# Layer-norm hats as 64-column operations with per-partition mean and deviation

## The chip, the cores and the metric

The kernel runs on the eight cores of one Trainium2 chip. Each core takes an eighth of the batch: 256 of the 2,048 users. Nothing is exchanged between cores. The metric is the device time of the slowest core in microseconds (us), from one launch.

## The reference

A two-block recommender with sequences of 64 tokens and 64 features. The tokens are looked up, a position is added, and masked tokens are zeroed. Each block normalises twice; at the end the last token of each user is multiplied with a table of 25,000 items.

```python
seq = (item_emb[input_ids] + pos_emb[None]) * mask
for i in range(2):
    x = q = _layernorm(seq, ln1_g[i], ln1_b[i])       # first norm
    x = _mha(q, seq, Wq[i], bq[i], Wk[i], bk[i], Wv[i], bv[i]) + q
    res = x = _layernorm(x, ln2_g[i], ln2_b[i])       # second norm
    x = relu(x @ W1[i] + b1[i]) @ W2[i] + b2[i] + res
    seq = x * mask
return _layernorm(seq, lnf_g, lnf_b)[:, -1, :] @ out_item_emb.T
```

`_layernorm` is `(x - mean) * rsqrt(var + 0.001) * g + b` over the 64 features of a token. The part before gain and bias, `(x - mean) * rsqrt(...)`, is called the hat here. Gain and bias are applied later, by ScalarE.

## The kernel before, in words

A core holds 16,384 tokens in 128 tiles of 128 tokens (partitions, two users' sequences) by 64 features. Eight such tiles (512 columns) are worked on together and called a lane; there are four lanes and four passes, so 16 times eight tiles. The first block runs on all tokens. The second block is only needed for the last token of each user and is done as a "row part" (names with `rs`, `rows`, `done`) with one row per user.

The order of work is written out by hand in `all_halves`. Each call of a half works on two lanes: `first` is the front of the block for two lanes (first norm, queries, keys, scores, softmax), `second` is the back of it for the two lanes of the half before (attention output, second norm, the two dense layers), so that one half holds the front of one pair and the back of the other. Some halves have also `rows=` (scores of the row part) or `done=` (its output). The last halves carry the end of the row part and slices of the table product. PE, ScalarE (ACT) and VectorE (DVE) have each a list of the same halves in the same order (`half_pe`, `half_act`, `half_dve`) and meet through semaphores; the engines' queues are in order. In the profile the first halves are those whose first-norm statistics end at about 48, 80, 113, 146, 179, 212, 246 and 277 us. A half with the back of the last pair only starts at about 313.

POOL (GpSimd) runs a loop of its own: for each of the 128 tiles of a core, gather the 128 token rows by an indirect DMA (L1076), and four tiles later add the position (L1084) and multiply by the mask (L1086). VectorE and PE wait for `seq_made` of the lane they take.

First norm, on VectorE (`first_norm`): `bn_stats` for each of the eight tiles of both lanes (L830), then a chain of 13 operations on 16 columns for both lanes at once (`CHAIN`, `norm_step`, L778 to L812), which gives twice the mean (`sum`) and one over the deviation (`rstd`). Then for each lane one operation of 512 columns subtracts half of `sum` (L840, `cen1`), and one multiplies by `rstd` (L846, `hat1`); both take the per-token value as a broadcast second tensor. The flag of empty keys (`kflag`, L842) stands between them. PE transposes the hat (L431) for ScalarE, which applies gain and bias.

Second norm: PE transposes the sum of attention and query back into PSUM (`xtok`), `bn_stats` reads that (L850), the same chain runs again, interleaved with the query mask of the other pair (`query_mask`, with the wait for PE's query sums at L874) and, in halves with `rows=`, with small operations of the row part. Then `center` (L859, reading PSUM) for both lanes, in halves with `rows=` the operation that makes `G2B` (L985, waiting for PE's L658), then `scale` (L864) for both lanes. PE waits for `G2B` with four matmuls (L662), and VectorE's `flag2` operation (L996) waits for these. PE's transposes of the second hat come behind L662.

Of the kernel before, what the change touches and what calls it, by code (L numbers as in the profile page):

```python
# [12 lines left out]
WIDE = 2  # L13
# [17 lines left out]
CHAIN = ("sum", "diff", "m2", "spread", "var64", "seed", "half", "times", "newton", "e1", "e2", "poly", "rstd")  # L31
def norm_steps(k):
    return [(name + k,) for name in CHAIN]
def recommender(nc, ids, item_emb, pos_emb, wqT, wkT, wv, w1, w2, cols, rows, out_emb, const, out):
# [28 lines left out]
    with ctx:  # L63
# [57 lines left out]
        def S2N(u, n):  # L121
# [19 lines left out]
              ("sum", "diff", "m2", "rho", "tmp", "rstd")}  # L141
# [58 lines left out]
        dve_steps = (each("cen1", "hat1") + [("qs",), ("qsr",), ("qtok",)] + [("qrow", k) for k in range(4)]  # L200
                     + [(name, v) for v in range(WIDE) for name in ("max", "shift")]
                     + [(name, v) for v in range(WIDE) for name in ("den", "rden", "rq", "prob")]
                     + each("res1", "bn2") + each("cen2", "hat2", "seq2") + [("last", 0), ("last", 1)])
# [3 lines left out]
        DZ = [Steps(dve_z[g], norm_steps("") + [("kflag",)]) for g in GR]  # L207
        DY = [Steps(dve_y[g], norm_steps("")) for g in GR]
# [605 lines left out]
        def half_dve(dve, first=None, second=None, rows=None, done=None, end=None, slices={}, table=((), ())):  # L814
# [12 lines left out]
            def token_stats(v, u):  # L827
# [3 lines left out]
                m.then_inc(dve_b[g], 1)  # L831
            def first_norm():
# [3 lines left out]
                for name in CHAIN:  # L836
                    norm_step(dve, name, {q: sz[q][:, mine, 1, :] for q in sz}, lambda i: bn[:, mine, 1, :, i],
                              dve_z[g], lambda step: DZ[g].at(n, step))
                for v, u in lanes:
                    nc.vector.scalar_tensor_tensor(out=XN[u][:], in0=bc(sz["sum"][:, u, 1, :]), scalar=-0.5, in1=SEQ(n, u),  # L840
                                                   op0=ALU.mult, op1=ALU.add).then_inc(dve_g[g], 1)
                nc.vector.tensor_scalar(kflag[g][:, 0:WIDE, 0:TILES], sz["sum"][:, mine, 1, :], 0.0, None, ALU.is_equal).then_inc(dve_z[g], 1)  # L842
                for v, u in lanes:
                    dve.wait_ge(dve_z[g], DZ[g].at(n, "rstd"))
                    dve.wait_ge(dve_g[g], DL[g].at(n, "cen1", v))
                    nc.vector.tensor_tensor(XN[u][:], XN[u][:], bc(sz["rstd"][:, u, 1, :]), ALU.mult).then_inc(dve_g[g], 1)  # L846
# [11 lines left out]
            def center(v, u):  # L858
                nc.vector.scalar_tensor_tensor(out=XN[u][:], in0=bc(sz["sum"][:, u, 0, :]), scalar=-0.5,  # L859
                                               in1=pl[u][:].rearrange("p (t f) -> p t f", f=D),  # L860
# [306 lines left out]
```

## Time and profile before

| | |
|---|---|
| runs | 434.58, 434.93, 438.3 us; median 434.93 |
| profiled execution | 433.63 us, span 431.8 us (core 6), the eight cores 421.0 to 431.8 us |
| granted TensorE clock of core 6 | 0.873 |
| PE busy | 301.0 us, 70% of the span, 2154 matmuls |
| VectorE busy | 269.8 us, 62%, 1049 instructions |
| POOL busy | 234.7 us, 54%, 414 instructions |
| ScalarE busy | 166.3 us, 39% |
| HBM written | 25.60 MB, 50 stores of 500 KB |

A row of a timeline gives the start in us from the span's start, the time taken in us, the engine, the line of the kernel, the operation, the tile written and those read, the shapes, and how many instructions are merged in the row. In brackets stands how long the engine had been idle and what ended that. Durations of neighbouring VectorE instructions overlap a little, so what an instruction costs is read from start to start. "The page" is the summary of the profile.

### The profile page before, as it was taken

The numbers are of one execution on the slowest core, as the hardware profiler recorded it, in microseconds if no ns is written. First come the engines' busy times: TensorE is split into PE (matmuls) and PEld (weight loads), VectorE is DVE, ScalarE is ACT, GpSimd is POOL, SyncE is SP. The second block draws the span as 40 slices with busy tenths as digits, with TensorE's granted clock in tenths as the row PEclk, the third lists the DMA queues.
The fourth block names the chain that finished last, engine by engine and source line by source line (L and its number), as shares of the span: only waits on it lengthen the run. The fifth ranks groups of instructions, "written<-read, shape, count | busy, mean of one in ns | idle before, by whom it ended". The sixth has DMA issues, their size and how long they took to land.

```text
span 431.8 us, 6481 instructions; the slowest of 8 cores (421.0 to 431.8 us)
## 1 busy us (share of the span) xinstructions
PE 301.0 (70%) x2154; PEld 197.4 (46%) x2174; DVE 269.8 (62%) x1049; ACT 166.3 (39%) x296; POOL 234.7 (54%) x414
## 2 busy tenths in 40 slices
PE   0024295597698579778679789879866967999770
PEld 0013274474574455656547468556453512534210
DVE  7451517569668687988796986985876131335440
ACT  1003133344535534533422722630613734466440
POOL 5888888888888888888888788300000000000000
PEclk9998578699899999998869988986895976899995
DMA  5136103102100000000000000000000464389997
GB/s 147 22 105 202 52 6 101 49 11 55 52 6 16 4 5 6 5 6 5 4 4 5 7 4 6 2 1 2 0 2 0 175 241 172 137 326 352 345 351 278
DMA packets 16375, 35.27 MB, mean 82 GB/s; under 512 B 6448, under 2 KB 8225, under 8 KB 16214
## 3 DMA queue, kind: packets, MB, share of 16 engines
q1 hardware_dynamic: 10176, 26.32, 17.0%
q10 hardware_dynamic: 2070, 7.52, 5.4%
q0 software_dynamic: 4096, 1.03, 1.5%
q8 instruction: 17, 0.28, 0.3%
q14 instruction: 16, 0.13, 0.1%
HBM read 12.42 MB, written 25.60 MB: 88 GB/s over the span
## 4 chain that ended last, share of the span: by engine, by line
POOL 41%; PE 22%; DVE 18%; issue 8%; DMA 6%; SPq 2%; ACT 1%; POOLq 0%; DVEq 0%
POOL s_tokens L1076 25%; POOL s_tokens L1084 8%; POOL s_tokens L1086 8%; PE pl L515 5%; DMA out_scores<-s_outs 4%; PE po L515 3%; PE pl L431 3%; SPq L1063 2%; PE pl L610 2%; DMA s_fill_row<-in_item_emb 1%; PE pl L619 1%; DVE s_bn L830 1%; PE pm L627 1%; DVE s_S L900 1%; DVE s_st_den L891 1%
## 5 line engine op out<-in xcount | busy, mean ns | idle before, releaser
L1076 POOL DMA_INDIRECT s_tokens<-in_item_emb,s_idx_all x128 | 138.1, 1079 | 25.2 <-DVE s_tokens L360 4.7
L431 PE MATMUL pl<-s_ident,s_work 128*128 128x128 f32 x192 | 31.3, 303 | 29.2 <-DVE s_work L846 16.0
L1086 POOL TENSOR_TENSOR s_tokens<-s_tokens,s_kept_all 128x64 f32<-128x64 f32 x128 | 44.7, 349 | 10.0
L1084 POOL TENSOR_TENSOR s_tokens<-s_tokens,s_pos 128x64 f32<-128x64 f32 x128 | 46.9, 366 | 3.4
L515 PE MATMUL pl<-s_embT,s_hid 64*128 64x500 f32 x120 | 41.7, 660 | 2.9 <-ACT s_outs L526 2.8
L431 PEld LDWEIGHTS pl<-s_ident,s_work 128*128 128x128 f32 x192 | 23.4, 154 | 37.4 <-issue 19.8
L830 DVE BATCH_NORM_STATS2 s_bn<-s_tokens 128x6 f32<-128x64 f32 x128 | 17.4, 210 | 33.3 <-POOL s_tokens L1086 33.2
L526 ACT ACTIVATE s_outs<-pl 128x500 f32<-128x500 f32 x43 | 25.6, 633 | 23.5 <-PE pl L515 10.1
L515 PE MATMUL po<-s_embT,s_hid 64*128 64x500 f32 x80 | 29.7, 683 | 1.9 <-ACT s_outs L526 1.9
L431 PE MATMUL pl<-s_ident,s_tokens 128*128 128x128 f32 x64 | 10.8, 306 | 23.9 <-POOL s_tokens L1086 21.7
L750 ACT ACTIVATE s_work<-pl,s_col 128x512 f32<-128x512 f32 x16 | 11.8, 775 | 39.5 <-PE pl L431 39.4
L724 ACT ACTIVATE s_work<-pl,s_col 128x512 f32<-128x512 f32 x16 | 12.0, 777 | 35.8 <-PE pl L431 35.7
L298 PE MATMUL po<-s_ident,s_outs 128*128 128x128 f32 (+1 forms) x100 | 17.9, 335 | 9.3 <-DMA s_outs<-in_out_emb 8.3
L307 ACT ACTIVATE s_embT<-po 128x512 f32<-128x512 f32 (+1 forms) x25 | 14.1, 586 | 26.0 <-PE po L298 25.9
L515 PEld LDWEIGHTS pl<-s_embT,s_hid 64*128 64x128 f32 x120 | 14.0, 197 | 21.0 <-ACT s_outs L526 12.5
L526 ACT ACTIVATE s_outs<-po 128x500 f32<-128x500 f32 x32 | 18.6, 634 | 10.6 <-PE po L515 4.6
L639 PE MATMUL pl<-s_work 64*64 64x64 f32 x512 | 21.9, 246 | 0.0
L707 ACT ACTIVATE s_BLK<-pl 64x512 f32<-64x512 f32 x32 | 18.9, 590 | 5.0 <-PE pl L431 4.5
L850 DVE BATCH_NORM_STATS2 s_bn<-pl 128x6 f32<-128x64 f32 x128 | 19.1, 214 | 2.2 <-PE pl L431 2.2
L639 PEld LDWEIGHTS pl<-s_work 64*64 64x64 f32 x512 | 19.5, 157 | 1.9 <-issue 0.6
L298 PEld LDWEIGHTS po<-s_ident,s_outs 128*128 128x128 f32 (+1 forms) x100 | 14.4, 175 | 11.4 <-issue 10.9
L431 PEld LDWEIGHTS pl<-s_ident,s_tokens 128*128 128x128 f32 x64 | 8.0, 156 | 25.4 <-POOL s_tokens L1086 16.2
(218 smaller groups left out, 641.8 us busy)
## 6 DMA issues: line engine op xcount, KB each, us to landing
out_scores<-s_outs SPq DMA_DIRECT2D x50, 500.0 KB, 5.7
s_outs<-in_out_emb ACTq DMA_DIRECT2D x12, 512.0 KB, 4.6
s_tokens<-in_item_emb,s_idx_all POOLq DMA_INDIRECT x128, 2.5
s_S<-in_const ACTq DMA_DIRECT2D x1, 1025.0 KB, 7.8
s_work<-in_ids SPq DMA_DIRECT2D x16, 4.0 KB
s_last_i<-in_ids SPq DMA_DIRECT2D x8, 0.1 KB
s_outs<-in_out_emb ACTq DMA_DIRECT2D x1, 106.0 KB
s_S<-in_rows SPq DMA_DIRECT2D x1, 96.0 KB
```

Source lines behind the costliest of these rows:

```text
L298: m = nc.tensor.transpose(po[r % 2][:, a * P:a * P + n], raw[load % RAWS][0:n, at:at + 2, :].rearrange("p a f -> p (a f)"), ident[0:n, 0:n])
L307: nc.scalar.activation(embT[:, at:at + n * items // 2].rearrange("q (p a) -> q p a", a=items // 2)[:, :, EL * e:EL * e + EL], po[r % 2][:, ...
L431: m = nc.tensor.transpose(bank[:, x * P:(x + 1) * P], flat(tile, x * P, (x + 1) * P), ident[:])
L515: nc.tensor.matmul(banks[b][:, 0:NSL], hid[at, c * P:(c + 1) * P], embT[at, j * NSL:(j + 1) * NSL], start=True, stop=True).then_inc(produc ...
L526: m = nc.scalar.activation(to, banks[b][:, 0:NSL], ACT.Copy)
L639: m = nc.tensor.matmul(pl[u][h, k * S:(k + 1) * S], G[v][h, k * S:(k + 1) * S], KT[u][h, k * S:(k + 1) * S], start=False, stop=(k == TILES ...
L707: nc.scalar.activation(BLK[v][h, :, h], pl[u][h, :].rearrange("p (k i) -> p k i", i=S), ACT.Copy).then_inc(act_g[g2], 1)
L830: m = nc.vector.bn_stats(bn[:, u, 1, t, :], SEQ(n, u)[:, t, :])
L850: m = nc.vector.bn_stats(bn[:, u, 0, t, :], pl[u][:, t * D:(t + 1) * D])
L1076: nc.gpsimd.indirect_dma_start(out=tokens[:, q, t, :], out_offset=None, in_=item_emb, in_offset=bass.IndirectOffsetOnAxis(ap=idx_all[:, i: ...
L1084: nc.gpsimd.tensor_tensor(here, here, pos[:].unsqueeze(1).broadcast_to([P, PER, D]), ALU.add).then_inc(pos_added, 1)
L1086: nc.gpsimd.tensor_tensor(here, here, bc(kept_all[:, j * PER:(j + 1) * PER]), ALU.mult).then_inc(seq_made, 1)
```

## The change

Both norms make the hat tile by tile: one operation of 64 columns subtracts the mean and multiplies by `rstd`, both read as one value per partition. The centring steps `cen1` and `cen2` with their semaphore counts are gone. One operation on 16 columns halves `sum` into a new tile `mean`, behind `m2` in the chain. The `kflag` operation moves from between the two steps to the same place in the chain. The first hats wait for `rstd` of the chain, as do the second ones. In halves with a row part the operation that makes `G2B` now comes behind the whole second hat. The norms of the end (`end_norm`) stay as they were.

```diff
 CHAIN = ("sum", "diff", "m2", "spread", "var64", "seed", "half", "times", "newton", "e1", "e2", "poly", "rstd")
+def with_mean(*more):
+    return [(name,) for name in CHAIN[:3] + ("mean",) + more + CHAIN[3:]]
...
+            def mean_of(lanes_of, kind, sem, steps, m):
+                dve.wait_ge(sem, steps.at(m, "sum"))
+                nc.vector.tensor_scalar(sz["mean"][:, lanes_of, kind, :], sz["sum"][:, lanes_of, kind, :], 0.5, None, ALU.mult).then_inc(sem, 1)
+            def hat_tiles(u, kind, of):
+                for t in range(TILES):
+                    m = nc.vector.tensor_scalar(XN[u][:, t, :], of(t), sz["mean"][:, u, kind, t:t + 1], sz["rstd"][:, u, kind, t:t + 1],
+                                                ALU.subtract, ALU.mult)
+                return m
             def first_norm():
...
+                    if name == "m2":
+                        mean_of(mine, 1, dve_z[g], DZ[g], n)
+                        nc.vector.tensor_scalar(kflag[g][:, 0:WIDE, 0:TILES], sz["sum"][:, mine, 1, :], 0.0, None, ALU.is_equal).then_inc(dve_z[g], 1)
+                dve.wait_ge(dve_z[g], DZ[g].at(n, "rstd"))
                 for v, u in lanes:
-                    nc.vector.scalar_tensor_tensor(out=XN[u][:], in0=bc(sz["sum"][:, u, 1, :]), scalar=-0.5, in1=SEQ(n, u),
-                                                   op0=ALU.mult, op1=ALU.add).then_inc(dve_g[g], 1)
-                nc.vector.tensor_scalar(kflag[g][:, 0:WIDE, 0:TILES], sz["sum"][:, mine, 1, :], 0.0, None, ALU.is_equal).then_inc(dve_z[g], 1)
-                for v, u in lanes:
-                    dve.wait_ge(dve_z[g], DZ[g].at(n, "rstd"))
-                    dve.wait_ge(dve_g[g], DL[g].at(n, "cen1", v))
-                    nc.vector.tensor_tensor(XN[u][:], XN[u][:], bc(sz["rstd"][:, u, 1, :]), ALU.mult).then_inc(dve_g[g], 1)
+                    hat_tiles(u, 1, lambda t: SEQ(n, u)[:, t, :]).then_inc(dve_g[g], 1)
...
-            def center(v, u):
-                nc.vector.scalar_tensor_tensor(out=XN[u][:], in0=bc(sz["sum"][:, u, 0, :]), scalar=-0.5,
-                                               in1=pl[u][:].rearrange("p (t f) -> p t f", f=D),
-                                               op0=ALU.mult, op1=ALU.add).then_inc(dve_g[g2], 1)
-            def scale(v, u):
-                dve.wait_ge(dve_g[g2], DL[g2].at(n2, "cen2", v))
-                nc.vector.tensor_tensor(XN[u][:], XN[u][:], bc(sz["rstd"][:, u, 0, :]), ALU.mult).then_inc(dve_g[g2], 1)
+            def second_hat(v, u):
+                dve.wait_ge(dve_y[g2], DY[g2].at(n2, "rstd"))
+                hat_tiles(u, 0, lambda t: pl[u][:, t * D:(t + 1) * D]).then_inc(dve_g[g2], 1)
...
+                    if name == "m2":
+                        mean_of(mine2, 0, dve_y[g2], DY[g2], n2)
...
             if second is not None:
-                center(*lanes2[0])
-                center(*lanes2[1])
+                second_hat(*lanes2[0])
+                second_hat(*lanes2[1])
             if rows is not None:
                 dve.wait_ge(pe_row, PR.at(rows, "g2"))
                 nc.vector.scalar_tensor_tensor(out=G2B[:, :, 0:16], ...
-            if second is not None:
-                scale(*lanes2[0])
-                scale(*lanes2[1])
```

## Rows read from the trace of the kernel before

**Rows 1.** The page: the chain that ended last, shares of the span by line.
```profile
POOL s_tokens L1076 25%; POOL s_tokens L1084 8%; POOL s_tokens L1086 8%; PE pl L515 5%; DMA out_scores<-s_outs 4%; PE po L515 3%; PE pl L431 3%; SPq L1063 2%; PE pl L610 2%; DMA s_fill_row<-in_item_emb 1%; PE pl L619 1%; DVE s_bn L830 1%; PE pm L627 1%; DVE s_S L900 1%; DVE s_st_den L891 1%
```
**Rows 2.** Timeline of VectorE: first-norm statistics (start, us, what, idle before).
```profile
112.87 1.11 DVE L830 BATCH_NORM_STATS2 s_bn<-s_tokens 128x6 f32<-128x64 f32 x8 [3.27 <-POOL s_tokens L1086]
...
146.08 1.11 DVE L830 BATCH_NORM_STATS2 s_bn<-s_tokens 128x6 f32<-128x64 f32 x8 [3.27 <-POOL s_tokens L1086]
...
179.35 2.11 DVE L830 BATCH_NORM_STATS2 s_bn<-s_tokens 128x6 f32<-128x64 f32 x16
...
212.27 1.11 DVE L830 BATCH_NORM_STATS2 s_bn<-s_tokens 128x6 f32<-128x64 f32 x8 [2.49 <-POOL s_tokens L1086]
...
276.74 2.12 DVE L830 BATCH_NORM_STATS2 s_bn<-s_tokens 128x6 f32<-128x64 f32 x16
```
**Rows 3.** Timeline of VectorE: the first hats of the half at 277.
```profile
281.09 0.17 DVE L812 SCALAR_TENSOR_TENSOR s_sz_rstd<-s_sz_tmp,s_sz_rho 128x16 f32<-128x16 f32 x1
281.18 1.28 DVE L840 SCALAR_TENSOR_TENSOR s_work<-s_sz_sum,s_tokens 128x512 f32<-128x512 f32 x2
...
282.46 1.28 DVE L846 TENSOR_TENSOR s_work<-s_work,s_sz_rstd 128x512 f32<-128x512 f32 x2
283.67 0.14 DVE L922 COPY s_last_now<-s_last_all 128x1 f32<-128x1 f32 x1
```
**Rows 4.** Timeline of VectorE: the second hats of the half at 246.
```profile
266.02 1.28 DVE L859 SCALAR_TENSOR_TENSOR s_work<-s_sz_sum,pl 128x512 f32<-128x512 f32 x2
...
268.55 0.68 DVE L867 TENSOR_REDUCE s_st_max<-pl 128x8 f32<-128x512 f32 x1
```
**Rows 5.** Timeline of VectorE: statistics from PSUM; the pair with one per-partition scalar.
```profile
256.68 2.20 DVE L850 BATCH_NORM_STATS2 s_bn<-pl 128x6 f32<-128x64 f32 x16 [0.84 <-PE pl L431]
...
274.89 1.40 DVE L900 SCALAR_TENSOR_TENSOR s_S<-pl,s_col,s_work 128x512 f32<-128x512 f32 x2
```
**Rows 6.** Timeline of VectorE: the row part's hat at 158.89 and 289.72.
```profile
158.89 0.48 DVE L967 TENSOR_SCALAR s_rhat<-s_XLM,s_rs_mean,s_rs_rstd 128x64 f32<-128x64 f32 x1
...
289.72 0.31 DVE L967 TENSOR_SCALAR s_rhat<-s_XLM,s_rs_mean,s_rs_rstd 128x64 f32<-128x64 f32 x1
289.94 0.17 DVE L788 SCALAR_TENSOR_TENSOR s_sz_m<-s_sz_m,s_sz_diff 128x16 f32<-128x16 f32 x1
```
**Rows 7.** Waits, whole span: total us, times, longest us.
```profile
DVE s_st_qs L874 <- PE pm L627: 28.1, 8, 9.0
```
**Rows 8.** Timeline of VectorE: second hats and flag in the halves with a row part.
```profile
164.26 1.28 DVE L859 SCALAR_TENSOR_TENSOR s_work<-s_sz_sum,pl 128x512 f32<-128x512 f32 x2
167.49 0.28 DVE L985 SCALAR_TENSOR_TENSOR s_G2B<-pm,s_cbias,s_abrow 128x64 f32<-128x64 f32 x1 [1.95 <-PE pm L658]
...
168.99 0.68 DVE L996 SCALAR_TENSOR_TENSOR s_flag<-pr,s_idflag 128x512 bf16<-128x512 f32 x1
...
233.35 1.28 DVE L859 SCALAR_TENSOR_TENSOR s_work<-s_sz_sum,pl 128x512 f32<-128x512 f32 x2
...
236.07 0.68 DVE L996 SCALAR_TENSOR_TENSOR s_flag<-pr,s_idflag 128x512 bf16<-128x512 f32 x1
...
295.96 1.28 DVE L859 SCALAR_TENSOR_TENSOR s_work<-s_sz_sum,pl 128x512 f32<-128x512 f32 x2
...
301.61 0.69 DVE L996 SCALAR_TENSOR_TENSOR s_flag<-pr,s_idflag 128x512 bf16<-128x512 f32 x1 [0.86 <-PE pr L662]
```
**Rows 9.** Timeline of PE: the matmuls that wait for G2B.
```profile
234.88 1.06 PE L662 MATMUL pr<-s_S,s_G2B 128*32 128x512 f32 x8 [0.41 <-DVE s_G2B L985]
...
299.61 1.93 PE L662 MATMUL pr<-s_S,s_G2B 128*32 128x512 f32 x8 [0.38 <-DVE s_G2B L985]
```
**Rows 10.** Timeline of POOL: gathers beside and behind the first hats of one half.
```profile
183.14 1.04 POOL L1076 DMA_INDIRECT s_tokens<-in_item_emb,s_idx_all  x1
...
188.15 1.04 POOL L1076 DMA_INDIRECT s_tokens<-in_item_emb,s_idx_all  x1
...
190.07 1.04 POOL L1076 DMA_INDIRECT s_tokens<-in_item_emb,s_idx_all  x1
```

More of the change, by code:

```diff
@@ L140, in recommender @@
         sz = {k: sb("sz_" + k, [P, LANES, 2, TILES]) for k in
-              ("sum", "diff", "m2", "rho", "tmp", "rstd")}
+              ("sum", "diff", "m2", "rho", "tmp", "rstd", "mean")}
         st = {k: sb("st_" + k, [P, LANES, TILES]) for k in
@@ L199, in recommender @@
         pe_row = sem("pe_row")
-        dve_steps = (each("cen1", "hat1") + [("qs",), ("qsr",), ("qtok",)] + [("qrow", k) for k in range(4)]
+        dve_steps = (each("hat1") + [("qs",), ("qsr",), ("qtok",)] + [("qrow", k) for k in range(4)]
                      + [(name, v) for v in range(WIDE) for name in ("max", "shift")]
                      + [(name, v) for v in range(WIDE) for name in ("den", "rden", "rq", "prob")]
-                     + each("res1", "bn2") + each("cen2", "hat2", "seq2") + [("last", 0), ("last", 1)])
+                     + each("res1", "bn2") + each("hat2", "seq2") + [("last", 0), ("last", 1)])
         act_steps = (each("keyT", "qT") + [("kflagT",)] + each("g")
@@ L206, in recommender @@
         pe_steps = each("keyT", "hatT") + [("kflagT",)] + each("g", "v") + [("qs",)] + each("s", "pT", "pv", "xtok", "yT", "h", "o", "s2N")
-        DZ = [Steps(dve_z[g], norm_steps("") + [("kflag",)]) for g in GR]
-        DY = [Steps(dve_y[g], norm_steps("")) for g in GR]
+        DZ = [Steps(dve_z[g], with_mean("kflag")) for g in GR]
+        DY = [Steps(dve_y[g], with_mean()) for g in GR]
         DL = [Steps(dve_g[g], dve_steps) for g in GR]
```

## The prediction, made before the changed kernel was run

> **What bounds the kernel now.** I read the chain of work that ended last first, by line [rows 1]: POOL's gather and its two operations on each tile hold 41% of the span, the products with the table and the stores 14%, everything else is in small parts. That says "POOL", but the chain is an average over stages. So I went to VectorE's timeline and looked at each first statistics instruction (L830): only that one waits for POOL [rows 2]. I name the halves by when it runs. At 112.87 and 146.08 the second lane's statistics waited 3.27 us each for POOL, with VectorE idle. At 179.35 all 16 ran in one go, with no wait. At 212.27 there is a wait of 2.49 us, at 276.74 none. So POOL sets the pace up to 146, from there VectorE and PE in turn do, with one slack of 2.49 us left. From 313 on there is one half with a second norm only, and then no changed code: the products with the table and the stores (L515 and out_scores in rows 1). Their first step needs the last half's results, so what arrives late there ends late.
>
> **What one half pays now.** First norm, half at 277, where POOL is done [rows 3]: the two centrings start at 281.18, the two scalings at 282.46, the next work at 283.67: 2.49 us, of which about 0.08 is the kflag operation between them (1.28 for the first pair and its follower against 1.21 for the second), so 2.41 for two lanes. A 512-column operation thus costs 0.60 us from start to start. Second norm, half at 246 [rows 4]: 266.02 to 268.55, 2.53 us with POOL beside it; 4 x 0.60 = 2.4 undisturbed.
>
> **What a tile costs after.** 16 operations of 64 columns replace each four of 512. No row shows a run of such operations with two scalars read per partition. The nearest for a run is bn_stats over the same PSUM tiles: 16 in 2.20 us, at most 0.138 a piece, with no such scalar [rows 5]. The nearest for the form is L967, the same subtract-and-multiply with mean and rstd per partition on an SBUF tile of 64: it takes 0.31 us, and the next instruction starts 0.22 after it [rows 6]. What a scalar costs I take from L900: the pair with one per-partition scalar takes 1.40 us, the pair L859 without one 1.28 [rows 4, 5]; a pair holds one start-to-start gap and one duration, so 0.06 each, though the first's 512 columns could have hidden the reading. So the scalars are read in series. First norm (SBUF): 0.22 each, 16 x 0.22 = 3.5 us. Second norm (PSUM): 0.138 + 2 x 0.06 = 0.25, 16 x 0.25 = 4.0 us. Bounds: below, 0.13 a piece as if the scalars were free (2.1 us for 16); above, the whole duration without overlap, 0.31 and for PSUM 0.35 (5.0 and 5.6 us). I take 0.22 and 0.25 because the row of the same form says it.
>
> The Trainium skill, Vector Engine (DVE) Microarchitecture Reference, "Measured stream behaviour on trn2", gives about 75 ns per instruction plus 1.04 ns per column after overlap; at 512 columns that is 0.61 us, and the trace agrees. By it a tile would cost 0.142 us from PSUM, and the sum over the kernel would be close to nothing.
>
> **Part by part, per half.**
> - First hats: 3.5 against 2.41, +1.1. They now wait for rstd, which starts at 281.09 and takes 0.17, while the centring started 0.09 behind it without waiting [rows 3]: +0.1. The mean operation in the chain waits for "sum", which is written by then, and costs one such gap: +0.1. kflag only moves. Together +1.3. Queued behind on VectorE: the residual sums, for which PE's next transposes wait, so it is on the path. In the half at 246 VectorE waits 0.84 us for PE behind the residual sums [rows 5], so a part is covered: +1.0.
> - Second hats, halves without a row part: 4.0 - 2.4 + 0.1 = +1.7, all on VectorE, which doesn't idle there [rows 4]. The second mean lies in a chain that then waits for the query sums, 28.1 us in eight waits [rows 7]: nothing, covered by that wait; without the cover 0.1.
> - Second hats, halves with a row part (146, 212, 277): the two centrings, then G2B, then the two scalings. G2B feeds four matmuls (L662), and the flag operation (L996) waits for them. Before, the scalings stood in front of L996 and hid those matmuls; now nothing does. G2B runs when the 16 hats end. Half at 212 [rows 8]: 233.35+0.1+4.0 = 237.45, +0.28 for G2B, +0.06 to PE, +1.06 for the matmuls [rows 9], +0.05: L996 at 238.9 instead of 236.07, +2.8. Half at 146: 164.26 + the same 5.55 = 169.8 instead of 168.99, +0.8, as the wait for G2B's own input (1.95 us there) is now filled with hats. Half at 277: 295.96, matmuls 1.93 [rows 8, 9]: 302.4 instead of 301.61, +0.8.
> - The half at 313: second hats in front of the end: +1.8, with the mean uncovered.
> - POOL: it slows while VectorE works on SBUF. Beside the first hats two tiles took from 183.14 to 188.15, 5.01 us; the next took 1.92 [rows 10], so this costs it 1.17 a half. I count no change for it; bounds are in the rivals.
>
> **Sum.** Halves at 80 and 113: +3.0 each, under the 3.27 us of slack: 0. At 146: 1.3+0.8 = 2.1. At 179: +3.0, then the wait of 2.49 at 212 is used up: 2.6. At 212: +1.3+2.8: 6.7. At 246: +1.0+1.7: 9.4. At 277: +1.3+0.8: 11.5. At 313: +1.8: 13.3. The profiled execution took 433.63 us for a span of 431.8; 433.6+13.3 = 446.9. The median of three runs is 434.93, 1.3 above it, so the prediction on the median's scale is 448.
>
> **Rivals.**
> 1. *Scalars cost nothing in a run* (0.13 a tile). For: bn_stats. Against: 0.22 behind L967, 0.06 on L900. First hats 2.1+0.2 for 2.41, second 2.2+0.1 for 2.4: -0.1 each; the half at 212 loses its cover for L662, +1.0. Sum +0.5: 435, no change. Chance 0.08.
> 2. *Faster*: as 1, and the small operations let POOL through. Its 1.17 us a half come back over the five halves that precede the gate at 212: 5 x 1.17 = 5.8 earlier, which VectorE can follow, as it waits at 113, 146 and 212. 5.8-0.5 = 5.3: 430. It needs a tile below about 0.14 us, since VectorE at 0.22 overtakes the gate. Chance 0.03.
> 3. *POOL shut out*: POOL gets nothing for the whole 3.5 us of first hats instead of 1.17, +2.3 in each of five halves: the gate moves from 212.27 to 223.9, 9 us beyond VectorE's 214.9, and the end to 457. It decides once POOL loses over 0.5 us more a half than now. Speaks for it: one L967 took 0.48 instead of 0.31 while POOL worked [rows 6], so this form does collide. Against: POOL's own operation gets its turn between VectorE's. Chance 0.09.
> 4. *No overlap at all*: 0.31 and 0.35 a tile. First hats +2.8, second +3.3, beyond the slack from the start; by the same sum +36: 471. Against: every short operation in the trace starts 0.08 before the last one ends. Chance 0.05.
>
> The Trainium skill, SBUF — State Buffer, "Who interferes with whom", says that a one-source VectorE operation in its two-port mode and a GpSimd operation hold the shared port pair in turn, each for one whole instruction. By that rule it is rival 3 with a short hold: POOL waits for one tile at a time, not for all.
>
> **How the numbers follow.** The forecast (0.75) has a range of its own of 440 to 455: 0.03 us of error a tile moves the sum by 16 x 0.03 x 10 sets, 5 us, and the covered halves eat some. Rivals 1, 2 and 4 are left out at both ends, rival 3 is taken in up to its price: 439 to 457. A change under 1% (4.3 us) can't be told from none. Slower by over 1%: 0.75+0.09+0.05 = 0.89; within 1%: 0.08; faster: 0.03.
>
> **What would show it.** In the profile after: the 16 first hats in about 3.5 us with the next instruction 0.22 behind each, the second ones in 4.0; L830 at the half of 212 without a wait for POOL; L996 waiting 1.1 to 2 us for L662 in the three row halves; the last half starting 11 to 12 us later, the stretch from the first product to the end as long as before. A tile at 0.13 us would make it wrong downwards, a POOL gate later than VectorE upwards.

## The result, and where the time went

The changed kernel takes 448.34 us (median of four runs, 447.93 to 449.18), the kernel before beside it 434.75: 1.030 times as long, 95% interval 1.024 to 1.036. In some executions the cores of one die show a lower clock and take longer; medians, ranges and ratios of the changed kernels here and below leave these out, and where only two others are left, both are given instead. The profiled execution took 448.35 us for a span of 446.6 (core 3). I compare core 6 with core 6, since the rows of before are its rows.

The chain that ended last, shares of the span by engine and by line (the page of the kernel after), answers [rows 1]:

```profile
DVE 40%; PE 31%; POOL 13%; DMA 6%; issue 5%; SPq 2%; ACT 1%; POOLq 0%; DVEq 0%; ACTq 0%
DVE s_work L839 12%; POOL s_tokens L1079 8%; PE pl L433 5%; DMA out_scores<-s_outs 4%; PE pl L517 4%; PE pl L612 4%; DVE s_bn L832 3%; PE pl L621 3%; PE po L517 3%; PE pm L629 3%; POOL s_tokens L1087 2%; POOL s_tokens L1089 2%; DVE s_work L901 2%; SPq L1066 2%; DVE s_S L904 2%
```

POOL's three lines fell from 41% to 12% of the chain, and the tile operation (L839) leads it with 12%. The bound moved from POOL to VectorE and PE.

The first-norm statistics of core 6 after (timeline of VectorE, columns as in [rows 2]) show when each half starts:

```profile
79.32 1.11 DVE L832 BATCH_NORM_STATS2 s_bn<-s_tokens 128x6 f32<-128x64 f32 x8 [3.38 <-POOL s_tokens L1089]
110.05 2.13 DVE L832 BATCH_NORM_STATS2 s_bn<-s_tokens 128x6 f32<-128x64 f32 x16
144.20 2.12 DVE L832 BATCH_NORM_STATS2 s_bn<-s_tokens 128x6 f32<-128x64 f32 x16
184.72 2.11 DVE L832 BATCH_NORM_STATS2 s_bn<-s_tokens 128x6 f32<-128x64 f32 x16
219.47 2.12 DVE L832 BATCH_NORM_STATS2 s_bn<-s_tokens 128x6 f32<-128x64 f32 x16
...
291.60 2.12 DVE L832 BATCH_NORM_STATS2 s_bn<-s_tokens 128x6 f32<-128x64 f32 x16
```

No wait for POOL from 110 on, where [rows 2] had 3.27 us twice and 2.49 us once. The table gives the ends of these statistics, and the start of the first product with the table, as means over the eight cores of each profiled execution (us):

| | 80 | 113 | 146 | 179 | 212 | 246 | 277 | first product | product to end |
|---|---|---|---|---|---|---|---|---|---|
| before | 81.3 | 113.9 | 146.7 | 181.6 | 212.6 | 247.3 | 277.2 | 334.7 | 92.3 |
| after | 80.2 | 112.5 | 146.4 | 186.0 | 220.6 | 260.0 | 292.4 | 354.0 | 90.4 |
| difference | -1.1 | -1.4 | -0.3 | +4.4 | +8.0 | +12.7 | +15.2 | +19.3 | -1.9 |

So the loss starts with the half at 146, as predicted. It is larger than predicted (+19.3 up to the first product, not +13.3), and a part comes back behind it. On core 6: +17.75 and then -3.9. The mean core thus loses 17.4 us, the slowest one, which makes the time, only 14.8 (spans of 431.8 and 446.6): before, the eight cores spread from 421.0 to 431.8, after, from 440.7 to 446.6.

**The hats.** VectorE, core 6: one over the deviation, the 16 first hats of the last full half and the next operation [rows 3]:

```profile
296.09 0.17 DVE L814 SCALAR_TENSOR_TENSOR s_sz_rstd<-s_sz_tmp,s_sz_rho 128x16 f32<-128x16 f32 x1
296.30 3.66 DVE L839 TENSOR_SCALAR s_work<-s_tokens,s_sz_mean,s_sz_rstd 128x64 f32<-128x64 f32 x16
299.87 0.15 DVE L926 COPY s_last_now<-s_last_all 128x1 f32<-128x1 f32 x1
```

From 296.30 to 299.87 are 3.57 us for 16, 0.223 each. The second hats and what follows them in the halves with a row part [rows 8], and PE's matmuls in the middle one [rows 9]:

```profile
166.40 4.13 DVE L839 TENSOR_SCALAR s_work<-pl,s_sz_mean,s_sz_rstd 128x64 f32<-128x64 f32 x16
171.81 0.28 DVE L991 SCALAR_TENSOR_TENSOR s_G2B<-pm,s_cbias,s_abrow 128x64 f32<-128x64 f32 x1 [1.29 <-PE pm L660]
174.15 0.69 DVE L999 SCALAR_TENSOR_TENSOR s_flag<-pr,s_idflag 128x512 bf16<-128x512 f32 x1 [2.06 <-PE pr L664]
...
241.41 4.12 DVE L839 TENSOR_SCALAR s_work<-pl,s_sz_mean,s_sz_rstd 128x64 f32<-128x64 f32 x16
245.45 0.28 DVE L991 SCALAR_TENSOR_TENSOR s_G2B<-pm,s_cbias,s_abrow 128x64 f32<-128x64 f32 x1
247.79 0.69 DVE L999 SCALAR_TENSOR_TENSOR s_flag<-pr,s_idflag 128x512 bf16<-128x512 f32 x1 [2.06 <-PE pr L664]
```
```profile
245.78 1.93 PE L664 MATMUL pr<-s_S,s_G2B 128*32 128x512 f32 x8 [1.40 <-DVE s_G2B L991]
```

241.41 to 245.45 are 4.04 us, 0.252 a tile. Then VectorE stands still for 2.06 us until L664 is done, where [rows 8] had scalings.
**POOL got faster.** The tile that POOL works on beside the first hats of the half at 80, core 6, before and then after (gather, position, mask, next gather):

```profile
84.48 1.41 POOL L1076 DMA_INDIRECT s_tokens<-in_item_emb,s_idx_all  x1
85.92 0.64 POOL L1084 TENSOR_TENSOR s_tokens<-s_tokens,s_pos 128x64 f32<-128x64 f32 x1
86.64 0.63 POOL L1086 TENSOR_TENSOR s_tokens<-s_tokens,s_kept_all 128x64 f32<-128x64 f32 x1
87.42 1.04 POOL L1076 DMA_INDIRECT s_tokens<-in_item_emb,s_idx_all  x1
```
```profile
85.30 1.05 POOL L1079 DMA_INDIRECT s_tokens<-in_item_emb,s_idx_all  x1 [0.15 <-issue]
86.38 0.33 POOL L1087 TENSOR_TENSOR s_tokens<-s_tokens,s_pos 128x64 f32<-128x64 f32 x1
86.79 0.36 POOL L1089 TENSOR_TENSOR s_tokens<-s_tokens,s_kept_all 128x64 f32<-128x64 f32 x1
87.30 1.06 POOL L1079 DMA_INDIRECT s_tokens<-in_item_emb,s_idx_all  x1 [0.15 <-issue]
```

2.94 us from gather to gather beside the 512-column operations, 2.00 beside the tiles. VectorE pays the other side: a group of 16 tiles took 3.98 us at 83.47, with POOL at work, and 3.66 at 296.30 without. The Trainium skill, SBUF — State Buffer, "Who interferes with whom", says that a VectorE instruction with two SBUF inputs contends with a GpSimd instruction that reads SBUF; the two wide operations are of that form (hat and broadcast value both in SBUF), and the trace agrees. The tile operation has one such input and its per-partition values, and POOL's 2.00 us beside it are only 0.08 above its undisturbed 1.92 [rows 10].

**The clock.** Windows of core 6 (stretch and its length; busy us and instructions of PE, PE's weight load, VectorE, ScalarE, POOL; granted clock; DMA share; GB/s), before and then after:

```profile
146.00:250.00 104.00, 84.07 (x742) 60.59 (x752) 86.98 (x363) 43.27 (x76) 90.22 (x151) 0.93 0.03 5
320.00:430.00 110.00, 78.82 (x296) 33.44 (x297) 43.42 (x161) 48.58 (x89) 0.00 (x0) 0.84 0.64 233
```
```profile
146.00:250.00 104.00, 86.78 (x673) 61.65 (x673) 83.93 (x390) 37.22 (x66) 89.41 (x159) 0.76 0.03 5
320.00:430.00 110.00, 86.95 (x401) 41.55 (x399) 55.85 (x216) 54.81 (x102) 0.00 (x0) 0.90 0.52 191
```

In 146 to 250 PE did fewer matmuls (673 for 742) in more busy time, at 0.76 instead of 0.93. A mean of 0.76 between the two levels is 48% of the time at 1.2 GHz, one of 0.93 is 14%. Over the eight cores the means are 0.81 and 0.93. In the last stretch it is the other way: 0.90 for 0.84, in the mean 0.90 for 0.85. Inside the table products this is one stretch on core 6, the second 15 us behind the first product, before and then after:

```profile
352.00:367.00 15.00, 12.77 (x34) 4.02 (x34) 2.06 (x7) 6.17 (x12) 0.00 (x0) 0.61 0.37 148
```
```profile
370.00:385.00 15.00, 12.96 (x47) 4.37 (x45) 2.55 (x10) 7.34 (x15) 0.00 (x0) 0.77 0.43 172
```

34 matmuls at 0.61 against 47 at 0.77. The kernel before has this on its core 0, where the tail is short, too:

```profile
347.00:362.00 15.00, 12.80 (x51) 4.49 (x50) 2.54 (x10) 7.71 (x16) 0.00 (x0) 0.78 0.43 172
```

The tail, from the first product to the end, took 89.9 to 94.6 us on the eight cores before and 90.0 to 90.6 after. Its length goes with the clock of this one stretch: before, 0.78 on the two cores with 89.9 us, 0.73 on the two with about 92, 0.61 on the four with 92.9 to 94.6; after, 0.77 or 0.78 on all eight. That is the time that came back.

### The profile page after: what moved, and what is told of

Its sections match the earlier page's. It is cut to its first block, busy times and chain, and to the rows that moved or that the text cites. A ratio compares the mean times of both kernels' runs of the same rounds, so it can differ in the third digit from the quotient of the medians.

```text
span 446.6 us, 6693 instructions; the slowest of 8 cores (440.7 to 446.6 us)
## 1 busy us (share of the span) xinstructions
PE 315.0 (71%) x2174; PEld 206.4 (46%) x2174; DVE 294.6 (66%) x1257; ACT 166.9 (37%) x296; POOL 222.3 (50%) x414
## 4 chain that ended last, share of the span: by engine, by line
DVE 40%; PE 31%; POOL 13%; DMA 6%; issue 5%; SPq 2%; ACT 1%; POOLq 0%; DVEq 0%; ACTq 0%
DVE s_work L839 12%; POOL s_tokens L1079 8%; PE pl L433 5%; DMA out_scores<-s_outs 4%; PE pl L517 4%; PE pl L612 4%; DVE s_bn L832 3%; PE pl L621 3%; PE po L517 3%; PE pm L629 3%; POOL s_tokens L1087 2%; POOL s_tokens L1089 2%; DVE s_work L901 2%; SPq L1066 2%; DVE s_S L904 2%
## 5 line engine op out<-in xcount | busy, mean ns | idle before, releaser
L1079 POOL DMA_INDIRECT s_tokens<-in_item_emb,s_idx_all x128 | 133.9, 1046 | 25.4 <-DVE s_tokens L362 5.1
L433 PE MATMUL pl<-s_ident,s_work 128*128 128x128 f32 x192 | 38.1, 343 | 44.8 <-DVE s_work L839 37.4
L433 PEld LDWEIGHTS pl<-s_ident,s_work 128*128 128x128 f32 x192 | 27.1, 174 | 56.0 <-issue 25.2
L1087 POOL TENSOR_TENSOR s_tokens<-s_tokens,s_pos 128x64 f32<-128x64 f32 x128 | 43.8, 342 | 3.4
L1089 POOL TENSOR_TENSOR s_tokens<-s_tokens,s_kept_all 128x64 f32<-128x64 f32 x128 | 39.6, 309 | 10.0
L839 DVE TENSOR_SCALAR s_work<-pl,s_sz_mean,s_sz_rstd 128x64 f32<-128x64 f32 x128 | 33.0, 334 | 0.3
L839 DVE TENSOR_SCALAR s_work<-s_tokens,s_sz_mean,s_sz_rstd 128x64 f32<-128x64 f32 x128 | 32.2, 333 | 0.3
L300 PE MATMUL po<-s_ident,s_outs 128*128 128x128 f32 (+1 forms) x100 | 20.6, 372 | 11.4 <-DMA s_outs<-in_out_emb 10.8
L300 PEld LDWEIGHTS po<-s_ident,s_outs 128*128 128x128 f32 (+1 forms) x100 | 16.5, 196 | 13.8 <-issue 13.2
L612 PE MATMUL pl<-s_work,s_bd_m 128*128 128x512 f32 x32 | 21.0, 792 | 0.0
```

Of the source, the lines that this page charges most:

```text
L300: m = nc.tensor.transpose(po[r % 2][:, a * P:a * P + n], raw[load % RAWS][0:n, at:at + 2, :].rearrange("p a f -> p (a f)"), ident[0:n, 0:n])
L433: m = nc.tensor.transpose(bank[:, x * P:(x + 1) * P], flat(tile, x * P, (x + 1) * P), ident[:])
L612: nc.tensor.matmul(pl[u][:], bd["m"][:], QT[u][:], start=True, stop=True).then_inc(pe_g[g], 1)
L839: m = nc.vector.tensor_scalar(XN[u][:, t, :], of(t), sz["mean"][:, u, kind, t:t + 1], sz["rstd"][:, u, kind, t:t + 1], ALU.subtract, ALU.mult)
L1079: nc.gpsimd.indirect_dma_start(out=tokens[:, q, t, :], out_offset=None, in_=item_emb, in_offset=bass.IndirectOffsetOnAxis(ap=idx_all[:, i: ...
L1087: nc.gpsimd.tensor_tensor(here, here, pos[:].unsqueeze(1).broadcast_to([P, PER, D]), ALU.add).then_inc(pos_added, 1)
```

## The experiments

Theory: (a) each per-partition value costs VectorE about 0.06 us an instruction, and that makes the tiles slow; (b) the flag's wait for L664 is uncovered; (c) PE's longer gaps in front of the hats lower TensorE's clock, and this adds to the loss. Rivals: the number of instructions makes the tiles slow; the gaps only accompany the clock.

**e1_first_only**: the first norm changed, the second as before. The kernel after with

```diff
-                second_hat(*lanes2[0])
-                second_hat(*lanes2[1])
+                center(*lanes2[0])
+                center(*lanes2[1])
...
+                scale(*lanes2[0])
+                scale(*lanes2[1])
```

> Only the first norm's hats are made tile by tile; the second norm and the place of G2B are as before. Theory A (each set of first hats costs VectorE 1.3 us more, one slack of 2.49 us is left): 438 to 439 us. Theory B (on top of A, TensorE gets a lower clock in the halves from 146 to 250 because it stands idle longer for the hats, and a higher one in the products at the end): the first products start about 7 us later than before while the whole is only 3 to 4 us longer, with the granted clock of 148 to 220 clearly below the 0.95 of before. Rival (the small operations shut POOL out): the statistics of the half at 80 would end later than before's 81.0 to 81.9 us; if POOL instead gains from them, earlier by about 1 us.

Measured: two executions of 438.6 and 439.55 us, beside 433.9 for the kernel before. First product at 342.8 (mean over the cores), +8.1. Clock in 146 to 250: 0.885, so the delay and the lower clock of theory B came; the whole is 4.7 to 5.7 us longer, not 3 to 4. The statistics of the halves at 80 and 113 end 0.9 and 1.7 us earlier than before.

**e2_second_only**: the second norm changed, the first as before (`cen1`, `kflag`, `hat1` as in the removed lines of the diff).

> Only the second norm's hats are made tile by tile, with G2B behind them; the first norm is as before. Theory A (+1.7 us a half, +0.8 to 2.8 with a row part, +1.8 in the last): 441 to 443 us. Theory B (clock as well): the first products start 10 to 12 us later than before, and 2 to 4 us of that come back in the end as a higher clock there; granted clock of 148 to 250 below 0.9. If A and B hold, the delays of the first products in this kernel and in the one with first hats only add up to about the 18 to 19 us of the full change.

Measured: 442.98 us (441.32 to 444.62), ratio 1.019 (1.011 to 1.027). First product at 345.4, +10.7; clock 0.86. The 2 to 4 us that theory B wanted back at the end did not come: the tail takes 92.0 us for 92.3. The statistics of the halves at 80, 113 and 146 end 0.3, 1.0 and 1.3 us earlier, and POOL's last operation 4.4 us earlier than before (mean over the cores), against 7.9 in e1_first_only. So a part of POOL's gain belongs to the second norm: its scaling before (L864) has two SBUF inputs too. 8.1 + 10.7 = 18.8 of the 19.3 of the whole change, so the two norms add up.

**e3_g2b_between**: `G2B` between the second hats of the two lanes.

```diff
                 second_hat(*lanes2[0])
-                second_hat(*lanes2[1])
             if rows is not None:
                 dve.wait_ge(pe_row, PR.at(rows, "g2"))
                 ...
+            if second is not None:
+                second_hat(*lanes2[1])
```

> The full change, but G2B is made between the second hats of the two lanes instead of behind both. Theory A (the four matmuls behind G2B are no longer hidden: 0.8 to 2.8 us in three halves, about 4.4 in all): 1 to 2 us less in each of the three row halves, VectorE's wait in front of the flag operation from 1.2 to 2.1 us down to under 0.5, total 444 to 446 us. Rival (TensorE, not the order of G2B, sets those halves; its own transposes then come later): wait moved to the scores' maximum of the row part, total unchanged at 447 to 449.

Measured: 445.61 us (445.38 to 448.81), ratio 1.029 (1.022 to 1.037), an interval that holds the 1.030 of the full change. In the trace the first product starts at 351.7, 2.3 earlier, and the tail takes 90.4 as there. Timeline of VectorE, core 6:

```profile
241.49 2.11 DVE L839 TENSOR_SCALAR s_work<-pl,s_sz_mean,s_sz_rstd 128x64 f32<-128x64 f32 x8
244.46 0.28 DVE L990 SCALAR_TENSOR_TENSOR s_G2B<-pm,s_cbias,s_abrow 128x64 f32<-128x64 f32 x1 [0.86 <-PE pm L660]
244.66 2.10 DVE L839 TENSOR_SCALAR s_work<-pl,s_sz_mean,s_sz_rstd 128x64 f32<-128x64 f32 x8
246.80 0.69 DVE L1000 SCALAR_TENSOR_TENSOR s_flag<-pr,s_idflag 128x512 bf16<-128x512 f32 x1
```

The 2.06 us wait of the flag is gone: eight hats cover the matmuls. But `G2B` now waits 0.86 us for its input L660, so 5.31 us instead of 6.38 lie between the start of the hats and the flag. In the half at 146 the flag comes only 0.2 us earlier behind the statistics (27.62 for 27.83 us), as `G2B` waited for L660 there already. Part (b) is real and smaller than the 1 to 2 us a half that I expected.

**e4_one_scalar** and **e5_no_scalar**: how much the per-partition values cost.

```diff
-                    ... of(t), sz["mean"][:, u, kind, t:t + 1], sz["rstd"][:, u, kind, t:t + 1],
+                    ... of(t), sz["mean"][:, u, kind, t:t + 1], 50.0,         # e4_one_scalar
+                    ... of(t), 0.001, 50.0,                                   # e5_no_scalar
```

> The changed kernel, but the tile operation takes only the mean as a per-partition value and a constant in place of one over the deviation (the scaling by the deviation is left out). Theory (each per-partition scalar costs about 0.06 us in the cadence): 16 tiles from PSUM at 0.19 us each (0.25 with both scalars, 0.13 with none), 3.1 us for 16; from SBUF at 0.16, 2.6 us. Rival (the first scalar is free or the two are read together, so that only having any scalar counts): 0.25 or 0.13, unchanged against one of the two neighbours. Time by the theory 441 to 444.

> The changed kernel, but the tile operation takes constants in place of both per-partition values (subtraction of the mean and scaling by the deviation are left out, the number and size of the operations stay). Theory: 16 tiles from PSUM at 0.13 to 0.14 us, 2.2 us for 16 instead of 4.12; the 12 us of the change vanish except for the lost cover in front of the flag operation in the halves with a row part and the extra mean operation: time 433 to 437 beside a kernel before of about 434.5, first product within 2 us of before's 334.7. Rival (the cost is the number of instructions, whatever they read): tiles at 0.2 or more and a time above 443. The prediction's rival 1 gives 435.

Timeline of VectorE, core 6, groups of 16 tiles from PSUM and from SBUF with POOL done, with one value and then with none:

```profile
270.36 3.16 DVE L839 TENSOR_SCALAR s_work<-pl,s_sz_mean 128x64 f32<-128x64 f32 x16
286.15 2.69 DVE L839 TENSOR_SCALAR s_work<-s_tokens,s_sz_mean 128x64 f32<-128x64 f32 x16
```
```profile
263.08 2.19 DVE L839 TENSOR_SCALAR s_work<-pl 128x64 f32<-128x64 f32 x16
277.89 1.73 DVE L839 TENSOR_SCALAR s_work<-s_tokens 128x64 f32<-128x64 f32 x16
```

Less one duration (0.276 and 0.254 with one value, 0.215 and 0.189 with none; 0.334 and 0.307 with both) and divided by 15, the start-to-start times are:

| per-partition values | from PSUM | from SBUF |
|---|---|---|
| 2 (after) | 0.252 us | 0.223 us |
| 1 (e4_one_scalar) | 0.192 us | 0.162 us |
| 0 (e5_no_scalar) | 0.132 us | 0.103 us |

0.06 us for each value, in all four steps. Part (a) holds, and the number of instructions alone did not make the change slow: with none, 16 tiles from PSUM take 2.19 us, less than the 2.5 of the four wide operations. e4_one_scalar took 441.46 us (one execution), in its expected range. e5_no_scalar took 425.09 us (422.5 to 425.99), ratio 0.976 (0.973 to 0.980), and my 433 to 437 missed it. Its first product starts at 328.3, 6.4 us before the kernel before, and 3.7 of that is there at the half at 146 (143.0 against 146.7), where POOL is the gate. I had left POOL's gain out again.

**e6_split**: nothing by tiles on VectorE. It makes the hat of the first lane with two wide operations, ScalarE that of the second lane by tiles, in both norms. The kernel before with

```diff
+            def act_hat(u, kind, of):
+                for t in range(TILES):
+                    m = nc.scalar.activation(XN[u][:, t, :], of(t), ACT.Identity, scale=sz["rstd"][:, u, kind, t:t + 1], bias=sz["nm"][:, u, kind, t:t + 1])
+                return m
...
+            nc.vector.scalar_tensor_tensor(out=sz["nm"][...], in0=sz["sum"][...], scalar=-0.5, in1=sz["rstd"][...], op0=ALU.mult, op1=ALU.mult)
```

> The kernel before, with lane 0's hats on VectorE in two operations of 512 columns and lane 1's hats on ScalarE in eight operations of 64 columns (scale rstd, bias minus mean times rstd, one more small VectorE operation a norm). Theory: both norms are ready about 1 us earlier and VectorE has 1.2 us less work in each, ScalarE stands idle at both places, so about 2 us a half from 146 on; POOL's gate at 212 (212.27) keeps the halves before it: 4 halves x 2 us = 8, with a part lost to the gate: 427 to 431 us. Rival (a ScalarE operation of 64 columns costs 0.25 us or more with its fixed cost, eight 2 us, and ScalarE delays the following scale-and-bias): 433 to 437.

Measured: 427.44 us (424.55 to 429.17), ratio 0.985 (0.976 to 0.993), faster than both kernels. First product at 328.9. The time is in the expected range, but not by the expected way: of these 5.8 us, 2.3 are there at the half at 146, 0.3 come from 146 to 277, where 2 us a half were expected, and 3.2 behind it. Timeline of ScalarE, core 6, the second lane's hats of one half:

```profile
83.24 2.76 ACT L724 ACTIVATE s_work<-s_tokens,s_sz_nm,s_sz_rstd 128x64 f32<-128x64 f32 x8 [0.71 <-DVE s_sz_nm L855]
98.76 2.47 ACT L724 ACTIVATE s_work<-pl,s_sz_nm,s_sz_rstd 128x64 f32<-128x64 f32 x8
```

A tile costs ScalarE 0.33 us from SBUF and 0.29 from PSUM, more than VectorE, but it runs beside VectorE's two wide operations on an engine that was 39% busy. ScalarE goes from 166 to 207 us.

**e9_split_first** and **e10_split_second**: the two halves of e6_split.

> The kernel before, with one part of e6_split: in the first norm only, ScalarE makes the hat of the second lane with 8 operations of 64 columns, VectorE that of the first lane with its two of 512; the second norm is as before. The two wide operations on SBUF that VectorE loses (1.2 us a half) both stood on the path and held POOL. Theory (most of e6_split's gain is here, since POOL sets the pace up to the half at 146 and VectorE behind it): first-norm statistics of the halves at 80 and 113 end about 1 us earlier each, first product at 329.5 to 331.5 (334.7 before, 328.9 with both norms split), time 429 to 432. Rival (VectorE's work behind 146 is what counts, both norms alike): product at 331.5 to 333, time 431.5 to 434.

> The kernel before, with the other part of e6_split: in the second norm only, ScalarE makes the hat of the second lane (8 operations of 64 columns from PSUM), the first norm is as before. Theory: the halves up to 146 don't move, the ones behind it get 0.5 to 1 us shorter where VectorE is the path; first product at 332 to 334.5, time 431.5 to 434.5. Rival (both norms alike): product at 331.5 to 333, time 430.5 to 433.

Measured: e9_split_first 430.48 us (425.37 to 431.48), ratio 0.990 (0.985 to 0.996), first product at 329.4. e10_split_second: two executions of 434.11 and 436.13 us beside 434.07 for the kernel before, first product at 334.9. So the gain is in the first norm; in the second nothing is gained, though 0.2 to 2.7 us up to the first product were expected. The rival "both alike" fell. That the wide operations stand against POOL explains a part: 2.1 of the 5.3 us in e9_split_first are there at the half at 146. Another 2.5 come between the half at 277, when POOL is done, and the first product, and their cause stays open.

**e7_pe_filled** and **e8_pe_filled_ahead**: part (c). Matmuls whose result nobody uses fill PE's waits in the changed kernel.

```diff
+            def filler(count, bank):
+                for _ in range(count):
+                    nc.tensor.matmul(bank[:, 0:P], ident[:], ident[:], start=True, stop=True, skip_group_check=True)
...
                     pe.wait_ge(act_g[g], AL[g].at(n, "keyT", v))
+                    filler(5 if v == 0 else 4, spare)
                     pe.wait_ge(dve_g[g], DL[g].at(n, "hat1", v))
...
+                    filler(12, spare)                         # e8_pe_filled_ahead alone
                 pe.wait_ge(dve_row, DR.at(rows, "g2"))
...
+                    filler(5 if v == 0 else 4, spare)         # e8: not in halves with a row part
                     pe.wait_ge(dve_g[g2], DL[g2].at(n2, "hat2", v))
```

> The changed kernel, with idle work for PE: ahead of PE's transposes of the hats (first hats: 5 and 4, second hats: 5 and 4, nearly all halves) it runs 9 additional 128x128 matmuls of a constant into a bank that nobody reads at that time; nothing uses their result. At 0.11 to 0.22 us each they take 1 to 2 us of the 2.4 + 1.4 us that PE waits there for the hats (timeline of PE at 192 and 194 in the changed kernel). Theory (the idle gaps of PE that the longer hats leave are what lowers the granted clock): the mean clock over the cores in 146 to 250, 0.81 in the changed kernel, comes back to about 0.9, the first table product starts at about 349 to 351 instead of 354, and the kernel takes 443 to 447. Rival (the clock there does not hang on these gaps, for instance it falls with the work done before): clock stays at 0.78 to 0.83, the additional matmuls cost what they overhang, product at 354 to 357, time 448 to 452.

> Again the changed kernel with idle work for PE, but placed better: in halves with a row part the additional matmuls of the second hats (12) stand ahead of PE's wait for G2B, where it idles 3.4 us, and none behind it; in e7_pe_filled they stood behind that wait, with the hats long done, and took 2.5 + 1.3 us of PE's path in the half at 212 (timeline of PE at 245.5 and 248.7). The rest is as in e7_pe_filled. Theory (the longer hats cost time also through the clock that PE's gaps lower, and this part comes back if the additional work costs nothing itself): mean clock in 146 to 250 of 0.88 to 0.93 against 0.81, first table product at 350 to 352 instead of 354, time 444 to 447. Rival (the clock comes back but gives no time, since VectorE sets the path in these halves): product at 353 to 355, time 447 to 451.

e7_pe_filled: 452.62 us, ratio 1.040 (1.036 to 1.043). The clock in 146 to 250 came back (0.93), the time didn't: first product at 354.4. Timeline of PE, core 6, in the half at 212:

```profile
243.64 1.94 PE L673 MATMUL pr<-s_S,s_G2B 128*32 128x512 f32 x8 [3.38 <-DVE s_G2B L1002]
245.50 2.50 PE L581 MATMUL po<-s_ident 128*128 128x128 f32 x10
247.80 1.06 PE L433 MATMUL pl<-s_ident,s_work 128*128 128x128 f32 x4
```

The additional work (x10, five matmuls) stands behind a wait of 3.38 us, when the hats of L433 are long there, and costs its full 2.3 us. The theory had the clock right and this price wrong. Put ahead of that wait (e8_pe_filled_ahead), the window of core 6 and its timeline of PE:

```profile
146.00:250.00 104.00, 87.45 (x779) 62.78 (x778) 90.08 (x396) 40.65 (x72) 89.34 (x160) 0.98 0.03 6
```
```profile
237.02 2.94 PE L581 MATMUL po<-s_ident 128*128 128x128 f32 x24
240.44 1.06 PE L675 MATMUL pr<-s_S,s_G2B 128*32 128x512 f32 x8 [0.48 <-DVE s_G2B L1004]
```

and VectorE's statistics, `G2B` and flag in the half at 146:

```profile
143.19 2.13 DVE L845 BATCH_NORM_STATS2 s_bn<-s_tokens 128x6 f32<-128x64 f32 x16
...
168.46 0.28 DVE L1004 SCALAR_TENSOR_TENSOR s_G2B<-pm,s_cbias,s_abrow 128x64 f32<-128x64 f32 x1
169.93 0.69 DVE L1012 SCALAR_TENSOR_TENSOR s_flag<-pr,s_idflag 128x512 bf16<-128x512 f32 x1 [1.19 <-PE pr L675]
```

The four matmuls of G2B take 1.06 us again, and the flag waits 1.19 us instead of 2.06. Clock 0.97 in the mean over the cores, first product at 346.3 instead of 354.0, time 442.85 us (441.44 to 447.15), ratio 1.024 (1.018 to 1.031) for 1.030. That is more than either side had expected (product at 350 to 352, time 444 to 447). The two intervals of the ratio overlap, the trace doesn't leave it at that: PE does more work, VectorE the same, and on every core the first product starts earlier, by 7.7 us in the mean. So part of the loss was the clock. Its clock is above that of the kernel before (0.93), so these 7.7 us are probably more than the clock had cost the change; how much more was not measured.

**e11_before_filled** and **e12_split_filled**: the same in the kernel before and in e6_split, with 4 additional matmuls for each lane's hat and 8 ahead of the wait for G2B.

> The kernel before, unchanged but for idle work for PE in the places of e8_pe_filled_ahead, a little less of it: 4 additional 128x128 matmuls of a constant ahead of the transposes of each lane's hat, first and second norm, and 8 ahead of the wait for G2B in halves with a row part. Five of them took 1.38 us in e7_pe_filled, so 4 take 1.1. Theory (additional work helps only where PE has long gaps that lower its clock; before, PE waited for the hats 6.4 us in 146 to 250 and its mean clock there was 0.93 already): clock up by at most 0.05, what it gives is taken by the additional work, first product at 333 to 337 (334.7 before), time 433 to 438. Rival (it is worth the 7.7 us that it gave in the changed kernel): product at 327 to 329, time 427 to 429.

> e6_split (second lane's hats on ScalarE) with the same additional matmuls as e11_before_filled. Theory: as there, its clock of 0.91 in 146 to 250 leaves little to give back, and PE waits less for hats: first product at 328 to 332 (328.9 without them), time 427 to 431. Rival: product at 322 to 325, time 421 to 424.

Measured: e11_before_filled 430.86 us (429.24 to 432.32), ratio 0.990 (0.986 to 0.993), clock 0.97. The time is below the 433 to 438 that I expected, though its first product is only 0.7 us earlier (334.0); the slowest core's span is 428.9 for 431.8. e12_split_filled 423.64 us (421.98 to 425.96), ratio 0.974 (0.970 to 0.978): the fastest kernel of this study that makes both norms in full. My 427 to 431 missed it and the rival's 421 to 424 holds it. Where its gain lies was not read.

## Why the prediction was right, and which steps were not

The median is 0.3 us from the 448 predicted. The place of the loss, the price of a tile and the uncovered matmuls were right. But the prediction has no term for TensorE's clock, it left POOL unchanged and it took the tail to be as long as before; the first cost time, the other two gave some. On core 6, by whose rows the sum was made, the first product comes 17.75 us later for 13.3 in the sum, and the tail is 3.9 us shorter for 0. That the two nearly cancel is luck, and the number is closer than its working deserves.

- **Price of a tile**: 0.25 and 0.22 predicted, 0.252 and 0.223 measured. The row that decided was the one of the same form [rows 6], with 0.06 a value from the pair of [rows 5]. By 75 ns and 1.04 ns a column in the Trainium skill, Vector Engine (DVE) Microarchitecture Reference, "Measured stream behaviour on trn2", the estimate for a tile was 0.142; 0.132 is measured from PSUM without per-partition values (e5_no_scalar), which is near, and 0.252 with two (the changed kernel), which is not.
- **First hats wait for the deviation, and the mean costs a gap**: 0.2 predicted; statistics end to first hat 2.32 us before and 2.58 after in the half of [rows 3], 0.26.
- **Slack of 3.27 us in the halves at 80 and 113**: held, nothing was lost there.
- **Second mean and chain covered by the wait for the query sums**: held. That wait is 28.1 us in eight waits after, as in [rows 7].
- **G2B behind all hats**: the place was right. VectorE waits for L664 in all three row halves, 2.06 us each on core 6, and on core 0 1.19, 1.43 and 2.06; the term used 1.06 us for the matmuls in the half at 212 and on core 6 they took 1.93, since the clock was low there.
- **POOL counted unchanged**: wrong. Without the wide operations on SBUF it gained 0.94 us on the tile shown above, 1.1 to 1.4 us by 80 and 113. I had read the 1.17 us of [rows 10] and used it for rival 2 alone. Here it gave little, since VectorE was the later one from 113 on. VectorE's tiles do meet POOL, but VectorE pays: 3.98 us for 16 beside POOL instead of 3.66.
- **Halves at 146 and 179**: +2.1 and +0.5 in the sum, +4.7 and +3.6 in the means over the cores. In the half at 146 of core 6 the flag comes 27.83 us behind the statistics instead of 21.80: 1.6 of these 6.0 are there at the residual sums (the first hats; 1.3 predicted), 1.4 come in the stretch up to the second hats, where VectorE waits for PE's transposes and query sums, 2.2 between the start of the hats and G2B, whose input L660 is late, 0.8 at the flag. Most of the last three is PE at the lower clock, which the sum had no term for: with the clock up, in the same half of core 6 in e8_pe_filled_ahead, the flag comes 24.61 us behind the end of the statistics (143.19 + 2.13 to 169.93), so 3.2 of these 4.4 us are gone. Over the whole way with the clock up (e8_pe_filled_ahead) the halves from 146 on differ from before by +2.8, +2.0, +3.5, +2.1 and +2.7 up to the first product, together +13.1, with POOL's -1.5 ahead of them; the sum had +2.1, +0.5, +4.1, +2.7, +3.9 = +13.3. So each term is met to 1.5 us once the clock is up. That is no clean proof of them, since this clock is above that of the kernel before.
- **Halves at 212 and 246**: +4.1 and +2.7 predicted, +4.7 and +2.5 measured.
- **The tail as long as before**: wrong by 1.9 us in the mean and 3.9 on core 6, through the clock in its second 15 us. In all 14 profiled executions, 112 cores, a tail of 92.5 to 94.7 us goes with a clock of 0.61 there (41 cores), one of 90.7 to 92.2 with 0.73 (13), and one of 89.2 to 91.4 with 0.76 or more (58). The clock later in the tail does not decide: e3_g2b_between has the short tail on all cores (89.9 to 90.7) with a lower mean clock from the first product to the end (0.85) than the kernel before (0.87). What sets the clock in that stretch is open: whether the changed order or the later start makes the difference wasn't tried. e4_one_scalar has the long tail on all cores (93.6 to 94.0).

Rivals 1, 3 and 4 fell with the tile price and POOL's gain. The ground given against rival 4 was too wide: a short operation starts 0.08 us before the last one ends only where it doesn't wait for it; in the chain each starts about 0.04 behind. Rival 2 needed a tile under 0.14 us; e5_no_scalar is that kernel, and there POOL's gain came as that rival says, with 425.09 us where it gave 430.

## What to carry to other kernels

An operation that reads per-partition values cost 0.06 us more for each here, at 64 columns and, by the pair of L900 in [rows 5], at 512 too. At 512 columns that is a tenth of the price, at 64 two of them double it. So splitting a wide operation into tiles pays here only where the tiles need no such values or another engine has time for them. Before pricing an engine's added work, ask what its removed work was blocking, here POOL. And ask what longer waits do to TensorE: PE's gaps lower its clock, and here the 13.3 us of the sum became 19.3 up to the first product. Idle matmuls placed ahead of a real wait gave some of it back; placed behind it they cost time (1.040 for 1.030).

## What the hardware showed that I had not expected

- The cost of a per-partition value on VectorE is the same for the first and the second, and for PSUM and SBUF: 0.06 us.
- Three kernels came out faster with additional matmuls of no use: the ratio went from 1.030 to 1.024 in the changed one, from 1 to 0.990 in the one before, and from 0.985 to 0.974 in the split one. Each ratio is against the kernel before on its own chip, and the intervals of the first and the third pair overlap. The granted clock in 146 to 250 went from 0.81 to 0.97 in the changed kernel and from 0.93 to 0.97 in the one before. The Trainium skill, TensorE: Matmul & The Clock Gate, "Part 1: The HAM clock gate", says that the clock follows how busy PE has lately been; the traces agree as far as filled waits and the clock went up together.
- The stretch of the table products takes from 89.2 to 94.7 us by core and kernel, though its code never changed, and its length goes with the granted clock of its second 15 us: 92.5 us or more wherever that was 0.61, 91.4 or less wherever it was 0.76 or more.
